# The first batch's linear solve split between VectorE and GpSimd, with VectorE's factor rows and updates in PSUM

## The chip, the cores and the metric

The kernel runs on one core of a Trainium2 chip. The metric is the device time of one execution in microseconds (us); lower is better. The comparisons are between medians of repeated executions.

## What is computed

One decoder layer over two batches of 512 tokens with 128 features, in float32: a linear attention whose state is solved against at every token, a cross attention over 154 context tokens, and a mixture of 16 experts of which 4 are weighted in; each is followed by a residual and a layer norm. What matters here is the solve. For every token and each of the 16 heads there is an 8 x 8 matrix A, a decayed sum of outer products of keys plus a diagonal, and the unit query of that token as right side:

```
h_kk = fexp * h_kk + einsum('bhi,bhj->bhij', bkt, kt)
A = h_kk + diag_lamb
qs = cg_solve(A, qt, CG_ITERS)
ot = einsum('bhi,bhij->bhj', qs, h_kv)
```

The kernel replaces the 30 conjugate gradient steps by a direct solve, Gaussian elimination without pivoting.

## The kernel before

The kernel is written engine by engine (blocks `sync`, `tensor`, `scalar`, `gpsimd`, `vector`); each engine runs its instructions in the order written, and semaphores tie them together. `step` issues an instruction and waits for its end. `tt` is a tensor-tensor step of VectorE; all of them have the line 1111.

*Layout of the solve.* A batch has 512 tokens in four blocks of 128; the token of a block is the partition. The free dimension of `M` is [row i of 8][column j of 9][g of 64]: g counts 4 blocks x 16 heads, column 8 is the right side. So 64 systems stand side by side in each partition, and each operation of the elimination works on 64 columns times a number of matrix entries. `U` (in the tile `Akk`) holds the factor rows, `tmp` the products, `rpiv` the reciprocals of the pivots, `xsol` the solution.

*Order of the stages.* For batch 0: projections and replicated products on TensorE (`front`, items "k", "q", ..., ("rep", n), ("tr", d)), recurrences over tokens by VectorE scans (`scans`, lines 1159 and 1165), transposes back to the token layout, which ScalarE copies into `M` (`states`, semaphore `m_ready`). Then VectorE runs `eliminate(0, k)` for k = 0 to 7 and `substitute(0)`. In step k it takes the reciprocal of 64 pivots (line 1204), scales row k into `U`, and for the rows below, in up to two parts, multiplies out an update into `tmp` and subtracts it from `M`. With n = 7 - k, a factor row has n + 1 entries and the updates have some n(n + 1) entries; the second part leaves out columns that are already zero. The substitution is seven pairs of a product and a subtraction, and a last product with `qinv` writes `xsol` and raises `solved`. TensorE waits for `solved`, transposes `xsol` into PSUM bank 4 (line 433), VectorE multiplies it with the value states (`outputs`, line 1229), TensorE sums heads (`head_outputs`, line 441), and then come the norm, the projection, layer norm, and cross attention of batch 0, into which VectorE weaves the products and recurrences of batch 1. When the rows `x2` of batch 0 are there, TensorE starts the expert units; VectorE's second solve and the rest of batch 1 run beside them.

*What else runs beside the first solve.* TensorE and ScalarE do `front(1)`: items "k", "q", "ksum", "zb", "zf", "qT", "gh", "qss", "g2" use PSUM banks 0 to 3 in turn (`front_bank`), and each item waits until the last reader of its bank is done. After `eliminated`, raised by the last pivot's reciprocal, TensorE does items ("rep", 0) to ("rep", 2) and three warm-up matmuls (`keep_warm`, line 370). ScalarE makes the per-head masked copies of the keys, `KS`, after `kxS_ready` (line 951), and query norms of batch 1. The context keys come from TensorE (line 596); ScalarE adds a bias into `kx` (line 934); GpSimd makes from it the tile `kxS`, a copy whose partitions 32 to 63 hold the rest left by rounding: a copy (line 1056), a memset (1057) and a subtraction (1058, both of its operands in SBUF). Behind these, GpSimd fills the value tiles `Vm` and `Vr` (lines 1061 to 1070), which the maxima step of the cross attention waits for, and later splits expert weights into two parts (lines 1081, 1083).

*Queues.* The expert weights come over SP's queue and wait for `rep_sb`; the change moves no DMA.

Of the kernel before, what the change touches and what calls it, by code (L numbers as in the profile page):

```python
# [23 lines left out]
P = 128  # L24
# [7 lines left out]
C = 154  # L32
# [21 lines left out]
def decoder_layer(nc, xTok, xT, ctxT, wqkv, wsmall, gw2, wo, cols, rowsb, xw, keysrw, b2, w1T, w2T, b1T, consts, out):  # L54
    ctx = ExitStack()
    with ctx:
# [77 lines left out]
        U = Akk[:].rearrange("p k (j g) -> p k j g", g=G)  # L134
        tmp = sb("tmp", [P, 24 * G])
# [63 lines left out]
        m_zero w4_diff w4_ready g_ready gT_ready gT_sb acc_in_ready acc_init keysq_ready key_ready kE_sb kx_ready kx_sb  # L199
        vx_ready vx_sb rc_ready ks_ready v_ready cE_ready kxS_ready ws_ready gslot_ready  # L200
        dve_chain act_chain pool_chain h_ready gelu_ready y_ready y_sb last_y_ready kept_done acc_done out_done fin_ready"""
# [20 lines left out]
        def front_bank(b, item):  # L222
            if isinstance(item, tuple):
                kind, n = item
                if b:
                    return 1 + n % 3 if kind == "rep" else (2, 3, 1, 2, 3)[n]
                return (n + 3) % 4 if kind == "rep" else (7, 4)[n % 2]
            return FRONT[1].index(item) % 4 if b else FIRST_BANKS[item]
# [132 lines left out]
        def _(pe):  # L361
# [68 lines left out]
            def solutions(b):  # L430
                pe.wait_ge(s["solved"], b + 1)
                for t in range(TB):
                    last = nc.tensor.transpose(PS[:, 4, t * P:(t + 1) * P], xsol[:, t * P:(t + 1) * P], ident)
                inc(last, "qsT_ready")
# [224 lines left out]
            pe.wait_ge(s["kx_sb"], NQ)  # L659
            pe.wait_ge(s["eliminated"], 1)  # L660
            for n in range(3):
                front(1, ("rep", n))
            keep_warm(5, 3)
# [94 lines left out]
        def _(act):  # L758
# [24 lines left out]

            def front(b):

                bank = {x: PS[:, front_bank(b, x), :] for x in FRONT[b]}
                act.wait_ge(s["k_ready"], b + 1)
                step(A(sq, bank["k"], ACT.Square), "ksq_ready")
                if b:

                    act.wait_ge(s["kv_ready"], DH * b)
                    nc.scalar.copy(kbeta, bank["k"]).then_inc(s["kcp_ready"], 1)
                act.wait_ge(s["ksum_ready"], b + 1)
                rsqrt(kinv, bank["ksum"], "kinv_ready")
                if b:
                    act.wait_ge(s["q_ready"], b + 1)
                    copy(qtok, bank["q"], "qcp_ready")
                act.wait_ge(s["zb_ready"], b + 1)
                step(A(beta, bank["zb"], ACT.Sigmoid), "beta_ready")
                act.wait_ge(s["zf_ready"], b + 1)  # L800
                step(A(fgt[:], bank["zf"], ACT.Sigmoid, bias=delta_col), "f_ready")
                act.wait_ge(s["gh_ready"], b + 1)
                copy(gateh, bank["gh"][0:DH, :], "ghc_ready")
                if b:
                    act.wait_ge(s["qt_ready"], b + 1)
                    step(A(qsq, bank["qT"], ACT.Square), "qsq_ready")
                act.wait_ge(s["g2_ready"], b + 1)
                step(A(gateT[:, b, :], bank["g2"], ACT.Sigmoid), "gate_ready")
                if not b:
                    act.wait_ge(s["qt_ready"], b + 1)  # L810
                    step(A(qsq, bank["qT"], ACT.Square), "qsq_ready")
                nc.scalar.preload_act_table_set(LNEXP)
# [71 lines left out]
            def rep_copies(b):  # L884

                act.wait_ge(s["solved"], b)
                for n in range(KEPT, NR):
                    if n == KEPT + 5:
                        act.wait_ge(s["kvec_ready"], b + 1)
                    act.wait_ge(s["rep_ready"], NR * b + n + 1)  # L890
                    copy(rep_copy(n), PS[:, front_bank(b, ("rep", n)), :], "rep_sb")
# [39 lines left out]
            def context_keys(qds):  # L931
                for qd in qds:
                    act.wait_ge(s["kx_ready"], qd + 1)
                    step(A(kx[0:96, qd, :], PS[0:96, 6 - qd % 2, 0:B * C], ACT.Identity,
                           bias=cols_sb[0:96, 3 + NQ + qd:4 + NQ + qd]), "kx_sb")
# [9 lines left out]
            front(1)  # L945

            act.wait_ge(s["kxS_ready"], 1)
            for b in range(B):
                for qd in range(NQ):
                    for a in range(4):  # L950
# [3 lines left out]
                act.wait_ge(s["act_chain"], count["act_chain"])  # L954
                copy(Kr[:, b, :, :, 0:CR].rearrange("p q a n -> p (q a) n"),
                     f(KS[:, b, :, :, P:C]).rearrange("p q a n -> p (q a) n"), "ks_ready")
            query_norms(1)
# [56 lines left out]
        def _(pool):  # L1014
# [19 lines left out]
            step(Gp.memset(M[:], 0.0), "m_zero")  # L1034
            step(Gp.memset(ctxR, 0.0))
# [19 lines left out]
            pool.wait_ge(s["kx_sb"], NQ)  # L1055
            step(Gp.tensor_copy(kxS[0:96], kx[0:96]))
            step(Gp.memset(f(kxS[96:P]), 1.0))
            step(Gp.tensor_tensor(kxS[32:64], kx[32:64], f(kxS[32:64]), ALU.subtract), "kxS_ready")
# [36 lines left out]
        def _(dve):  # L1095
# [103 lines left out]

            def eliminate(b, k, parts=range(5)):  # L1200

                n = DH - 1 - k
                if 0 in parts:
                    step(V.reciprocal(rpiv[:], M[:, k, k, :]), "eliminated" if k == DH - 1 else "dve_chain")
# [158 lines left out]
            scans(0)  # L1363
            states_copied(0)
            for k in range(DH):
                eliminate(0, k)
            substitute(0)
# [171 lines left out]
```

## Time and profile before

| | |
|---|---|
| median of 3 executions | 412.49 us (412.37 to 412.5) |
| the profiled execution's own time | 412.0 us |
| its span from first to last instruction | 409.8 us |
| TensorE matmul busy | 351.2 us (86%) |
| VectorE busy | 276.3 us (67%) |
| ScalarE busy | 203.3 us (50%) |
| GpSimd busy | 120.3 us (29%) |
| mean granted TensorE clock | 0.954 of full speed |

Busy shares are means over stages that are bound by different engines, so they say little by themselves; the stretches below tell more. A releaser in square brackets is what ended the idle time before an instruction. PE is TensorE, DVE VectorE, ACT ScalarE, POOL GpSimd, PEld the weight loads. PEclk is the granted TensorE clock, where 1.00 is 2.4 GHz and 0.50 is 1.2 GHz. Where several instructions are merged in a row, their count follows x. A matmul of float32 shows as two.

### The profile page before, as it was taken

What the parts mean: (1) busy time and instruction counts of PE and PEld (TensorE: products, weight loads), DVE (VectorE), ACT (ScalarE), POOL (GpSimd) and SP (SyncE); (2) the same over time, 40 slices, a digit from 0 to 9 for tenths busy, and PEclk for the clock granted to TensorE, in tenths of its full rate; (3) what the DMA queues carried; (4) which work ended last, traced back from release to release, by engine and by line L of the source; (5) the groups of instructions that cost most, each with busy time, mean ns of one, the idle gap of its engine ahead of it and who ended that gap; (6) DMA issues with size and microseconds to landing.
All of it is one profiled execution on the core that took longest, in us unless ns stands there. A gap on an engine that the chain in (4) does not pass through costs nothing. (4 is left out here: it accounts for less than half of the span.)

```text
span 409.8 us, 6039 instructions
## 1 busy us (share of the span) xinstructions
PE 351.2 (86%) x1990; PEld 262.0 (64%) x1990; DVE 276.3 (67%) x523; ACT 203.3 (50%) x345; POOL 120.3 (29%) x111
## 2 busy tenths in 40 slices
PE   8996700887989779999897889899999999999994
PEld 4363200332543559999766578459989999999994
DVE  3799999877999889999877785463572322313215
ACT  2572692013448474454348524674876444444442
POOL 5809600000400008635222222002242443434400
PEclk9999655889999999999999998999999999999999
DMA  6000000000320001223111110101131313223220
GB/s 186 26 2 2 0 0 0 0 0 0 83 73 2 2 1 53 76 79 103 53 52 54 51 51 16 37 2 52 53 101 57 103 51 103 87 67 103 66 63 27
DMA packets 17110, 19.82 MB, mean 48 GB/s; under 512 B 6440, under 2 KB 8384, under 8 KB 17088
## 3 DMA queue, kind: packets, MB, share of 16 engines
q1 hardware_dynamic: 17088, 19.55, 15.8%
q8 instruction: 12, 0.20, 0.2%
q14 instruction: 10, 0.08, 0.1%
HBM read 19.01 MB, written 0.52 MB: 48 GB/s over the span
## 5 line engine op out<-in xcount | busy, mean ns | idle before, releaser
L624 PEld LDWEIGHTS PS<-wrep,hid 128*128 128x128 f32 x1024 | 133.8, 192 | 11.2 <-issue 1.7
L914 ACT ACTIVATE hid<-PS,b_sb 128x512 f32<-128x512 f32 x128 | 86.9, 688 | 104.9 <-PE PS L612 104.7
L624 PE MATMUL PS<-wrep,hid 128*128 128x128 f32 x1024 | 135.2, 276 | 0.4 <-ACT hid L914 0.4
L1081 POOL TENSOR_TENSOR w1H<-wrep,onesq 128x512 fp32r<-128x512 f32 x32 | 43.5, 1358 | 248.5 <-PE PS L612 191.0
L610 PE MATMUL PS<-x2H,w1H 128*128 128x512 f32 x126 | 60.9, 483 | 0.0
L1347 DVE SCALAR_TENSOR_TENSOR x<-PS,gslot,x 128x128 f32<-128x128 f32 x56 | 15.8, 344 | 60.1 <-PE PS L624 60.1
L611 PE MATMUL PS<-x2L,w1H 128*128 128x512 f32 x126 | 49.7, 394 | 0.0
L612 PE MATMUL PS<-x2H,w1L 128*128 128x512 f32 x126 | 49.5, 393 | 0.0
L1083 POOL TENSOR_TENSOR w1L<-wrep,w1H 128x512 fp32r<-128x512 f32 x32 | 46.3, 1446 | 2.5
L416 PE MATMUL PS<-xT_sb,wrep 128*128 128x512 f32 x52 | 28.5, 659 | 21.3 <-issue 21.0
L416 PEld LDWEIGHTS PS<-xT_sb,wrep 128*128 128x128 f32 x52 | 9.8, 209 | 30.7 <-issue 29.1
L1111 DVE TENSOR_TENSOR tmp<-M,Akk 128x768 f32<-128x768 f32 (+6 forms) x22 | 27.6, 1254 | 0.8
L1263 DVE TENSOR_REDUCE nmx<-PS 128x4 f32<-128x616 f32 x32 | 24.2, 795 | 5.3 <-PE PS L477 5.3
L612 PEld LDWEIGHTS PS<-x2H,w1L 128*128 128x128 f32 x126 | 23.9, 190 | 6.0
L1111 DVE TENSOR_TENSOR M<-M,tmp 128x768 f32<-128x768 f32 (+6 forms) x22 | 25.8, 1173 | 0.8
L610 PEld LDWEIGHTS PS<-x2H,w1H 128*128 128x128 f32 x126 | 24.2, 192 | 2.6 <-issue 1.3
L611 PEld LDWEIGHTS PS<-x2L,w1H 128*128 128x128 f32 x126 | 24.3, 193 | 0.7 <-issue 0.5
L477 PE MATMUL PS<-KS,QS 96*128 96x308 f32 x64 | 17.3, 370 | 4.9 <-DVE QS L1252 2.8
L477 PEld LDWEIGHTS PS<-KS,QS 96*128 96x128 f32 x64 | 10.5, 194 | 12.3 <-DVE nmx L1263 7.0
L872 ACT ACTIVATE Pt<-PS 128x512 f32<-128x512 f32 x24 | 14.3, 598 | 7.3 <-PE PS L498 6.9
L498 PE MATMUL PS<-QS,KS 128*128 128x512 f32 x32 | 16.4, 536 | 1.0 <-ACT Pt L872 0.6
L1347 DVE SCALAR_TENSOR_TENSOR x<-PS,gates,x 128x128 f32<-128x128 f32 x32 | 9.0, 344 | 10.9 <-PE PS L624 10.8
(242 smaller groups left out, 497.5 us busy)
## 6 DMA issues: line engine op xcount, KB each, us to landing
wrep<-in_w1T SPq DMA_DIRECT2D x32, 256.0 KB, 2.8
wrep<-in_w2T SPq DMA_DIRECT2D x32, 256.0 KB, 2.6
xT_sb<-in_xT SPq DMA_DIRECT2D x2, 256.0 KB, 3.2
x_sb<-in_xTok SPq DMA_DIRECT2D x1, 512.0 KB
b_sb<-in_b1T SPq DMA_DIRECT2D x32, 2.0 KB, 2.4
out<-x_sb SPq DMA_DIRECT2D x2, 256.0 KB, 2.8
xw_sb<-in_xw SPq DMA_DIRECT2D x1, 256.0 KB, 4.2
wqkv_sb<-in_wqkv SPq DMA_DIRECT2D x1, 192.0 KB, 2.2
```

Of the source, the lines that this page charges most:

```text
L416: inc(mm(o, wrep[:, 0, n, :] if n < NK else wrep[:, 1, n - NK, :], xt, start=True, stop=True), "rep_ready")
L477: last = mm(PS[:, 4 + 2 * (n % 2) + k, 0:2 * C], QS[0:96, qd, t * P:(t + 1) * P], KS[0:96, b, qd, 2 * k:2 * k + 2, :].rearrange("p h c -> ...
L610: mm(o, w1H[:, k, blk], x2H[:, b, :], start=True, stop=False)
L611: mm(o, w1H[:, k, blk], x2L[:, b, :], start=False, stop=False)
L612: inc(mm(o, w1L[:, k, blk], x2H[:, b, :], start=False, stop=True), "h_ready")
L624: last = mm(PS[:, y_bank(u) if bank is None else bank, t * P:(t + 1) * P], hid[:, u % 2, c, t * P:(t + 1) * P], w2_sb[:, u % 2, c, :], sta ...
L914: A(hid[:, u % 2, c, :], PS[:, h_bank(b, n), :], ACT.Gelu, bias=b1_sb[:, u % 2, c:c + 1]).then_inc(s["gelu_ready"], 1)
L1081: Gp.tensor_tensor(chunks(w1H), chunks(w1_sb), bc(onesq[:], 1, FC), ALU.mult).then_inc(wh_ready[k], 1)
L1083: Gp.tensor_tensor(w1L[:, k, :], w1_sb[:, k, :], f(w1H[:, k, :]), ALU.subtract).then_inc(s["ws_ready"], 1)
L1111: step(V.tensor_tensor(o, a, c, op), name)
L1263: V.tensor_reduce(heads, tile, AX.X, ALU.max, negate=True), "mx_ready")
L1347: V.scalar_tensor_tensor(acc[:, b, t, :], PS[:, y_bank(u), t * P:(t + 1) * P], gate[:, t:t + 1], acc[:, b, t, :], ALU.mult, ALU.add).then_inc(
```

## The change

Only batch 0 is touched.

- *The split.* Of the 64 columns g, VectorE keeps the first `GV` = 44, and GpSimd eliminates and substitutes the last 20. VectorE makes the reciprocals for both: `last_pivot` releases GpSimd's step k, and VectorE waits for `last_rows` before the pivots of the next step. GpSimd writes its part of `xsol` and raises `solved_last`; TensorE waits for that before the third of the four transposes.
- *PSUM.* VectorE's factor row and reciprocals lie in bank 2 or 3 (`factor_row`), its products in banks 5 to 7 (`first_upd`), the right side and the solution in bank 4 (`first_y`). ScalarE copies each factor row to `U` in SBUF, for the substitution, and its last entry to `first_y` (`factors`); these copies stand between other work of ScalarE. VectorE waits for them (`factors_kept`) before it writes a bank again. Each tensor-tensor of VectorE's solve then has one operand in SBUF and one in PSUM.
- *Banks.* `front(1)` uses banks 0 and 1 in turn instead of 0 to 3. ("rep", 0) goes ahead of the solve's end, ("rep", 1) and ("rep", 2) wait for the last factor copies, and `keep_warm` has 2 matmuls instead of 3.
- *The key split.* ScalarE writes `kxS` directly and `kx` only in partitions 32 to 63; VectorE subtracts (`key_rows`) between the scans and the elimination; GpSimd's memset of the last partitions comes earlier. GpSimd's value tiles follow its solve.

The semaphores `kxH_ready`, `factors_ready`, `factors_kept`, `last_pivot`, `last_rows` and `solved_last` are new in the list of names.

```diff
@@ -132,6 +132,7 @@
         U = Akk[:].rearrange("p k (j g) -> p k j g", g=G)
+        GV = G - 20
         tmp = sb("tmp", [P, 24 * G])
@@ -225,7 +226,15 @@
                 return (n + 3) % 4 if kind == "rep" else (7, 4)[n % 2]
-            return FRONT[1].index(item) % 4 if b else FIRST_BANKS[item]
+            return FRONT[1].index(item) % 2 if b else FIRST_BANKS[item]
+        def factor_row(k):
+            row = PS[:, 2 + k % 2, 0:(DH - k) * GV].rearrange("p (j g) -> p j g", g=GV)
+            return row, PS[:, 2 + k % 2, DH * GV:(DH + 1) * GV]
+        first_y = PS[:, 4, 0:DH * GV].rearrange("p (i g) -> p i g", g=GV)
+        first_upd = PS[:, 5:8, :].rearrange("p b n -> p (b n)")
@@ -430,6 +439,8 @@
                 for t in range(TB):
+                    if b == 0 and t == GV // H:
+                        pe.wait_ge(s["solved_last"], 1)
                     last = nc.tensor.transpose(PS[:, 4, t * P:(t + 1) * P], xsol[:, t * P:(t + 1) * P], ident)
@@ -657,10 +668,12 @@
             pe.wait_ge(s["kx_sb"], NQ)
+            front(1, ("rep", 0))
+            pe.wait_ge(s["factors_kept"], DH - 1)
+            for n in range(1, 3):
+                front(1, ("rep", n))
             pe.wait_ge(s["eliminated"], 1)
-            for n in range(3):
-                front(1, ("rep", n))
-            keep_warm(5, 3)
+            keep_warm(5, 2)
             solutions(0)
@@ -781,6 +794,14 @@
+            def factors(ks):
+                for k in ks:
+                    row, _ = factor_row(k)
+                    act.wait_ge(s["factors_ready"], k + 1)
+                    copy(U[:, k, k:DH - 1, 0:GV], row[:, 0:DH - 1 - k, :], "act_chain")
+                    copy(first_y[:, k, :], row[:, DH - 1 - k, :], "factors_kept")
             def front(b):
@@ -795,6 +816,7 @@
                     copy(qtok, bank["q"], "qcp_ready")
+                    factors(range(0, 1))
                 act.wait_ge(s["zb_ready"], b + 1)
@@ -804,6 +826,7 @@
                     step(A(qsq, bank["qT"], ACT.Square), "qsq_ready")
+                    factors(range(1, 2))
                 act.wait_ge(s["g2_ready"], b + 1)
@@ -884,6 +907,7 @@
                 act.wait_ge(s["solved"], b)
+                act.wait_ge(s["solved_last"], b)
                 for n in range(KEPT, NR):
@@ -931,8 +955,10 @@
                     act.wait_ge(s["kx_ready"], qd + 1)
-                    step(A(kx[0:96, qd, :], PS[0:96, 6 - qd % 2, 0:B * C], ACT.Identity,
-                           bias=cols_sb[0:96, 3 + NQ + qd:4 + NQ + qd]), "kx_sb")
+                    A(kxS[0:96, qd, :], PS[0:96, 6 - qd % 2, 0:B * C], ACT.Identity,
+                      bias=cols_sb[0:96, 3 + NQ + qd:4 + NQ + qd]).then_inc(s["kxH_ready"], 1)
+                    step(A(kx[32:64, qd, :], PS[32:64, 6 - qd % 2, 0:B * C], ACT.Identity,
+                           bias=cols_sb[32:64, 3 + NQ + qd:4 + NQ + qd]), "kx_sb")
@@ -943,18 +969,22 @@
             front(1)
+            query_norms(1)
...
                 for qd in range(NQ):
+                    if b == 0 and qd:
+                        factors((range(2, 3), range(3, 4), range(4, 6))[qd - 1])
                     for a in range(4):
...
                 act.wait_ge(s["act_chain"], count["act_chain"])
+                if b == 0:
+                    factors(range(6, DH - 1))
                 copy(Kr[:, b, :, :, 0:CR].rearrange("p q a n -> p (q a) n"),
                      f(KS[:, b, :, :, P:C]).rearrange("p q a n -> p (q a) n"), "ks_ready")
-            query_norms(1)
             head_squares(0)
@@ -1032,6 +1062,7 @@
             step(Gp.memset(M[:], 0.0), "m_zero")
+            step(Gp.memset(f(kxS[96:P]), 1.0))
             step(Gp.memset(ctxR, 0.0))
@@ -1052,10 +1083,24 @@
-            pool.wait_ge(s["kx_sb"], NQ)
-            step(Gp.tensor_copy(kxS[0:96], kx[0:96]))
-            step(Gp.memset(f(kxS[96:P]), 1.0))
-            step(Gp.tensor_tensor(kxS[32:64], kx[32:64], f(kxS[32:64]), ALU.subtract), "kxS_ready")
+            pool.wait_ge(s["m_ready"], NM)
+            Ml, Ul, GL, LT = M[:, :, :, GV:], U[:, :, :, GV:], G - GV, (DH - 1) * GV
+            for k in range(DH):
+                n = DH - 1 - k
+                pool.wait_ge(s["last_pivot"], k + 1)
+                step(Gp.tensor_tensor(Ul[:, k, k:, :], Ml[:, k, k + 1:, :], bc(rpiv[:, GV:], 1, n + 1), ALU.mult))
+                if n:
+                    upd = tmp[:, LT:LT + n * (n + 1) * GL].rearrange("p (i j g) -> p i j g", i=n, j=n + 1)
+                    step(Gp.tensor_tensor(upd, bc(Ml[:, k, k + 1:DH, :], 2, n + 1), bc(Ul[:, k, k:, :], 1, n), ALU.mult))
+                    step(Gp.tensor_tensor(Ml[:, k + 1:, k + 1:, :], Ml[:, k + 1:, k + 1:, :], upd, ALU.subtract), "last_rows")
+            yl = Ul[:, :, DH - 1, :]
+            for j in range(DH - 1, 0, -1):
+                upd = tmp[:, LT:LT + j * GL].rearrange("p (i g) -> p i g", i=j)
+                step(Gp.tensor_tensor(upd, Ul[:, 0:j, j - 1, :], bc(yl[:, j, :], 1, j), ALU.mult))
+                step(Gp.tensor_tensor(yl[:, 0:j, :], yl[:, 0:j, :], upd, ALU.subtract))
+            pool.wait_ge(s["qinv_ready"], 1)
+            step(Gp.tensor_tensor(xsol[:].rearrange("p (g i) -> p i g", i=DH)[:, :, GV:], yl,
+                                  bc(qinv[:, 0, GV:], 1, DH), ALU.mult), "solved_last")
             pool.wait_ge(s["vx_sb"], 1)
@@ -1197,11 +1242,51 @@
+            def key_rows():
+                dve.wait_ge(s["kx_sb"], NQ)
+                dve.wait_ge(s["kxH_ready"], NQ)
+                tt(kxS[32:64], kx[32:64], f(kxS[32:64]), ALU.subtract, "kxS_ready")
+            def eliminate_first(k):
+                n = DH - 1 - k
+                row, rp = factor_row(k)
+                if k:
+                    dve.wait_ge(s["last_rows"], k)
+                step(V.reciprocal(rpiv[:, GV:], M[:, k, k, GV:]), "last_pivot")
+                if k == DH - 1:
+                    row, rp = first_y[:, k:, :], PS[:, 4, DH * GV:(DH + 1) * GV]
+                    dve.wait_ge(s["factors_kept"], k)
+                elif k >= 2:
+                    dve.wait_ge(s["factors_kept"], k - 1)
+                step(V.reciprocal(rp, M[:, k, k, 0:GV]), "eliminated" if k == DH - 1 else "dve_chain")
+                tt(row, M[:, k, k + 1:, 0:GV], bc(rp, 1, n + 1), ALU.mult)
+                cut = k + 1 + (n // 2 if n >= 4 else n)
+                for i0, i1 in ((k + 1, cut), (cut, DH)):
+                    ni, nj = i1 - i0, DH + 1 - i0
+                    if not ni:
+                        continue
+                    upd = first_upd[:, 0:ni * nj * GV].rearrange("p (i j g) -> p i j g", i=ni, j=nj)
+                    tt(upd, bc(M[:, k, i0:i1, 0:GV], 2, nj), bc(row[:, i0 - 1 - k:, :], 1, ni), ALU.mult,
+                       "factors_ready" if i1 == DH else "dve_chain")
+                    tt(M[:, i0:i1, i0:, 0:GV], M[:, i0:i1, i0:, 0:GV], upd, ALU.subtract)
+            def substitute_first():
+                for j in range(DH - 1, 0, -1):
+                    upd = tmp[:, 0:j * GV].rearrange("p (i g) -> p i g", i=j)
+                    tt(upd, U[:, 0:j, j - 1, 0:GV], bc(first_y[:, j, :], 1, j), ALU.mult)
+                    tt(first_y[:, 0:j, :], first_y[:, 0:j, :], upd, ALU.subtract)
+                dve.wait_ge(s["qinv_ready"], 1)
+                tt(xsol[:].rearrange("p (g i) -> p i g", i=DH)[:, :, 0:GV], first_y,
+                   bc(qinv[:, 0, 0:GV], 1, DH), ALU.mult, "solved")
             def eliminate(b, k, parts=range(5)):
...
                 if 0 in parts:
-                    step(V.reciprocal(rpiv[:], M[:, k, k, :]), "eliminated" if k == DH - 1 else "dve_chain")
+                    step(V.reciprocal(rpiv[:], M[:, k, k, :]))
                     tt(U[:, k, k:, :], M[:, k, k + 1:, :], bc(rpiv[:], 1, n + 1), ALU.mult)
@@ -1361,10 +1446,11 @@
             scans(0)
+            key_rows()
             states_copied(0)
             for k in range(DH):
-                eliminate(0, k)
-            substitute(0)
+                eliminate_first(k)
+            substitute_first()
             outputs(0)
```

## Rows read from the trace of the kernel before

**Rows 1.** The chain that ended last, by engine: shares of the span.
```profile
PE 41%; DVE 2%; ACT 1%; issue 0%; ACTq 0%; DVEq 0%
```

**Rows 2.** Busy time by stretch: start:end, length, busy us (count) of each engine, PEclk, DMA.
```profile
20.00:40.00 20.00, 16.14 (x74) 9.56 (x72) 19.88 (x21) 9.60 (x21) 8.98 (x9) 1.00 0.01 2
40.00:79.00 39.00, 15.32 (x29) 5.83 (x30) 37.02 (x53) 19.93 (x47) 7.77 (x16) 0.61 0.00 0
79.00:175.00 96.00, 82.32 (x401) 51.03 (x402) 85.54 (x114) 46.59 (x84) 21.21 (x12) 0.98 0.12 34
175.00:215.00 40.00, 38.22 (x255) 32.11 (x253) 35.75 (x63) 18.28 (x28) 14.08 (x10) 1.00 0.22 67
```

**Rows 3.** VectorE in order of time: start us, length us, engine, line, operation, out<-in.
```profile
39.99 0.55 DVE L1204 RECIPROCAL rpiv<-M 128x64 f32<-128x64 f32 x1
...
43.10 1.90 DVE L1111 TENSOR_TENSOR M<-M,tmp 128x1536 f32<-128x1536 f32 x1
...
77.73 1.08 DVE L1111 TENSOR_TENSOR xsol<-Akk,qinv 128x512 f32<-128x512 f32 x1
```

**Rows 4.** VectorE's groups by shape from 40 to 79 us: busy us, mean ns.
```profile
L1204 DVE RECIPROCAL rpiv<-M 128x64 f32<-128x64 f32 x8 | 4.4, 552 | 0.3
...
L1111 DVE TENSOR_TENSOR tmp<-M,Akk 128x1536 f32<-128x1536 f32 x1 | 1.8, 1757 | 0.0
...
L1111 DVE TENSOR_TENSOR Akk<-M,rpiv 128x512 f32<-128x512 f32 x1 | 0.7, 692 | 0.0
...
L1111 DVE TENSOR_TENSOR tmp<-Akk 128x64 f32<-128x64 f32 x1 | 0.2, 225 | 0.0
```

**Rows 5.** VectorE in order of time: a reciprocal of 4 columns.
```profile
218.03 0.18 DVE L1320 RECIPROCAL wsum<-wsum 128x4 f32<-128x4 f32 x1
```

**Rows 6.** VectorE in order of time: a product with one operand in PSUM.
```profile
31.08 0.69 DVE L1159 TENSOR_TENSOR x<-hid,PS 128x512 f32<-128x512 f32 x1
```

**Rows 7.** All engines in order of time: batch 1's outputs beside GpSimd.
```profile
204.58 4.87 DVE L1229 TENSOR_TENSOR Akv<-Akv,PS 128x512 f32<-128x512 f32 x8 [0.82 <-PE PS L433]
...
205.44 1.29 POOL L1081 TENSOR_TENSOR w1H<-wrep,onesq 128x512 fp32r<-128x512 f32 x1 [6.02 <-PE PS L612]
```

**Rows 8.** GpSimd in order of time: tensor-tensors of 16 and of 512 columns.
```profile
19.36 0.22 POOL L1051 TENSOR_TENSOR rcL<-rcomb,rcH 128x16 fp32r<-128x16 f32 x1
...
106.31 1.28 POOL L1081 TENSOR_TENSOR w1H<-wrep,onesq 128x512 fp32r<-128x512 f32 x1 [57.51 <-DMA wrep<-in_w1T]
```

**Rows 9.** ScalarE in order of time: a copy, and the first work after the solve.
```profile
40.05 0.59 ACT L792 COPY hid<-PS 128x512 f32<-128x512 f32 x1 [5.37 <-DVE Akv L1165]
...
86.48 0.63 ACT L841 ACTIVATE osq<-og 128x512 f32<-128x512 f32 x1 [22.30 <-DVE og L1111]
```

**Rows 10.** All engines in order of time: the last scans of batch 0.
```profile
31.69 1.39 DVE L1165 TENSOR_TENSOR_SCAN Akv<-fgt,hid 128x512 f32<-128x512 f32 x1
...
33.26 2.78 POOL L1058 TENSOR_TENSOR Osb<-Pt,Osb 32x1232 fp32r<-32x1232 f32 x1
...
33.58 3.54 DVE L1165 TENSOR_TENSOR_SCAN Akv<-fgt,x 128x512 f32<-128x512 f32 x1
...
37.62 1.21 DVE L1165 TENSOR_TENSOR_SCAN Akv<-fgt,x 128x512 f32<-128x512 f32 x1
```

**Rows 11.** Busy time by stretch, as in rows 2, for the granted clock.
```profile
71.00:74.00 3.00, 2.90 (x4) 1.38 (x5) 2.80 (x6) 0.00 (x0) 0.00 (x0) 0.50 0.00 0
79.00:87.00 8.00, 5.75 (x20) 1.38 (x20) 6.74 (x11) 0.52 (x1) 0.00 (x0) 1.00 0.00 0
88.50:91.50 3.00, 2.89 (x6) 1.42 (x7) 2.09 (x4) 1.21 (x2) 0.00 (x0) 0.50 0.00 0
```

**Rows 12.** All engines in order of time, in the second solve.
```profile
183.78 1.52 POOL L1081 TENSOR_TENSOR w1H<-wrep,onesq 128x512 fp32r<-128x512 f32 x1 [3.40 <-PE PS L612]
184.19 1.92 DVE L1111 TENSOR_TENSOR tmp<-M,Akk 128x768 f32<-128x768 f32 x1
```

**Rows 13.** TensorE in order of time: the head outputs of batch 0.
```profile
80.37 5.23 PE L441 MATMUL PS<-Akv,const_sb 128*32 128x512 f32 x16 [0.85 <-DVE Akv L1229]
```

More of the change, by code:

```diff
@@ L198, in decoder_layer @@
         ox_sb xt_ready on_ready onT_ready onT_sb xy_ready x2_ready x2T_ready x2H_ready x2L_ready lg_ready xsq_ready
-        m_zero w4_diff w4_ready g_ready gT_ready gT_sb acc_in_ready acc_init keysq_ready key_ready kE_sb kx_ready kx_sb
+        m_zero w4_diff w4_ready g_ready gT_ready gT_sb acc_in_ready acc_init keysq_ready key_ready kE_sb kx_ready kxH_ready kx_sb
         vx_ready vx_sb rc_ready ks_ready v_ready cE_ready kxS_ready ws_ready gslot_ready
-        dve_chain act_chain pool_chain h_ready gelu_ready y_ready y_sb last_y_ready kept_done acc_done out_done fin_ready"""
+        dve_chain act_chain pool_chain factors_ready factors_kept last_pivot last_rows solved_last h_ready gelu_ready y_ready y_sb last_y_ready kept_done acc_done out_done fin_ready"""
         s = {n: sem(n) for n in names.split()}
```

## The prediction

> **What bounds the kernel now.** I read the chain that ended last first. It holds only the last 187 us and is TensorE nearly throughout [rows 1]; it says nothing of the first half, where this change lies. So I go to busy time by stretch [rows 2]. The reader is to see that the bound changes hands: from 20 to 40 us VectorE is busy 19.88 of 20 us (the scans of batch 0), from 40 to 79 us 37.02 of 39 us with 53 instructions (the first solve) while TensorE works 15.3 us, ScalarE 19.9 us and GpSimd 7.8 us; from 79 to 175 us VectorE (85.5 of 96) and TensorE (82.3) share the work in one line of dependences; from 175 us on TensorE runs the expert units almost without a gap (38.2 of 40). The TensorE stream after 175 us starts when the x2 rows of batch 0 are there, and these hang on the first solve through outputs, attention and the second scans. So a microsecond cut from the stretch 20 to 79 us moves everything behind it. That is how the profile's 41% "TensorE" goes with a solve that no TensorE work hides.
>
> The solve runs from 39.99 us to the end of its last instruction at 78.81 us [rows 3]: 38.82 us, all VectorE, in sequence. Its groups by shape [rows 4] give a price: a tensor-tensor of 64 columns takes 225 ns, of 512 692 ns, of 1536 1757 ns, so 1.042 ns a column and 0.158 us fixed; 37.1 us busy in 38.82 leaves 0.034 us between two. Counting the code, the solve works 374 blocks of 64 columns: 36 in the factor rows, 2 x 137 in the updates, 2 x 28 in the substitution, 8 at the end. 23,936 x 1.042 ns = 24.94 us, 45 tensor-tensors x 0.192 = 8.64, eight reciprocals x (0.552 + 0.034) = 4.69, and 0.39 for the strided last one (1.08 against 0.69) give 38.66; the measured span is 0.16 above, of which 0.14 is one update stretched to 1.90 us [rows 3]. The model can be trusted for the other width.
>
> **The change, part by part.** (a) VectorE's solve at 44 columns. 374 x 44 x 1.042 ns = 17.15 us; 45 x 0.192 = 8.64; the last one's stride 0.27. Reciprocals are now two a step: 4 columns take 0.18 and 64 take 0.55 [rows 4, 5], so 6.2 ns a column; 44 take 0.43, 20 take 0.28, with gaps 0.78 a step, 6.22 us for eight (1.5 more than now). Sum 32.28 us. I put nothing on operands in PSUM: a product of one SBUF and one PSUM operand with 512 columns takes 0.69 us, as from SBUF alone [rows 4, 6], and eight in a row take 4.87 us [rows 7]. A VectorE write to PSUM has no row; nearest are those reads, 0.61 to 0.69 us against 0.69, so from -0.08 to +0.08 us on 34 writes, -2.7 to +2.7 us if all were at an end. I take 0.
>
> A table in the Trainium skill, VectorE: DVE Perf Modes, section on the TRN2 errata, gives an instruction that reads PSUM 62 cycles more than one that reads SBUF, 65 ns; on the 45 new tensor-tensors that read it that would make 2.9 us, and a gain by so much less (rival 3 holds that case). The equal 0.69 us above speaks against it here.
>
> (b) GpSimd's 20 columns. Its tensor-tensors of 512 columns take 1.28 us alone and those of 16 take 0.22 us [rows 8]: 2.14 ns a column, 0.19 fixed, some 0.08 between two. Per step it works a row of 20(n+1) columns and two updates of 20n(n+1), n = 7 to 0. Step 0: 2400 columns, 5.1 + 3 x 0.27 = 5.9 us, behind the pivot (0.28) and a crossing of engines each way (0.1): 6.4 us against VectorE's own 0.78 + 0.56 + 2 x 1.29 + 2 x 1.11 = 6.14. Step 1: 1820 columns, 5.1 against 5.1. Step 2: 4.0 against 4.2, and further on VectorE is longer by 0.2 to 0.4 us a step. So VectorE waits about 0.25 us in step 0 and hardly later. In the end GpSimd does a row, 14 instructions with 1120 columns and a last one: 7.1 us behind the last pivot, while VectorE needs 7.1 us from the start of that step, so solved_last comes 0.4 us after solved. Two of the four transposes run in that time; 0.15 us remains. Path: 32.28 + 0.25 + 0.15 = 32.7 us against 38.8, a gain of 6.1.
>
> (c) ScalarE's copies of the factor rows. Seven pairs, each 0.2 to 0.45 us by a copy of 512 at 0.59 [rows 9], stand between its own work. It has room: it idles 22.3 us before the first work after the solve [rows 9]. But it now waits inside front(1) for row 0, some 5 us after the solve's start, and the sigmoids, the squares and the 32 key scalings queue behind that. Counting through, copy k is done at 6, 12, 19, 21, 23, 24 and 26 us of the solve, while steps 2 to 6 need the one before last at 11, 16, 19, 22, 24 us and step 7 all at 25.8. Nearly all is in time; I charge 0.2 us at step 7, and 1 us is the bad end. Front(1) on two banks makes TensorE and ScalarE alternate; who needs beta and the gates does so 13 us after the solve, so this costs nothing.
>
> (d) The split of the keys moves. GpSimd's three instructions at 30.7 to 36.0 us go. The rows to see are [rows 10]: the scan at 33.58 lasts 3.54 us where its neighbour takes 1.21, exactly while GpSimd reads two SBUF operands from 33.26 to 36.04; another takes 1.39. That returns 2.33 + 0.18 = 2.5 us. VectorE does the subtraction itself, 1232 columns, 1.48 us, on the path. ScalarE writes each key tile once more, 0.5 us each; two of them stand before TensorE's rep 10, whose reader, the product at 31.08 us [rows 6], comes straight behind it; I charge 0.2 us. Net gain 0.8 us. The moved memset delays lamb and w3 by 1.2 us, before their readers.
>
> (e) The value tiles Vm and Vr follow the solve, some 5 us of GpSimd, under the outputs; their reader is the maxima step, 40 us later. One warm-up matmul goes and two replicated products come later, when rows are free: TensorE has about 8 half-products from 26 us of the solve on, by the granted clock half at 1.2 GHz and half at 2.4 [rows 11], done 1 to 2 us before the solution.
>
> Sum: 6.1 - 0.2 + 0.8 = 6.7 us. Against the profiled execution's own 412.0 us (span 409.8 and 2.2 around it) 405.3; against the median of 412.49, **405.8 us**.
>
> **Why the two engines may run side by side.** Rows against: the stretched scan, and in the second solve an update of 768 columns takes 1.92 us instead of 0.96 beside a GpSimd product that reads SBUF [rows 12]. All of these have two SBUF operands. The row for it: the eight outputs with one PSUM operand take 4.87 us while GpSimd works from 205.44 us on, at an unstretched 1.29 us [rows 7]. In the changed solve every VectorE instruction has one SBUF operand. What only inference carries is the PSUM write.
>
> **Rivals.** 1, *the lock stays* (slower): if instructions with a PSUM operand were held up as those with two in SBUF, GpSimd's 37 instructions (8720 columns, 25.7 us) would lie between VectorE's; 6 us pass under reciprocals, so the solve takes about 52 us, and the time is 425. It decides against the change once over 6.7 of the 25.7 us, a quarter, block VectorE. The eight outputs [rows 7] speak against it. Chance 0.05.
> 2, *GpSimd is the bound*: its views here have four dimensions and runs of 20 columns, not rows of 128 to 512. Its chain is 13.2 us fixed plus 8.72 us a ns; from 2.2 ns it sets the pace; at 2.6 ns 35.9 us, time 409; from 3.0 ns it is no better than now. Chance 0.14 for a remaining gain, 0.03 for a loss.
> 3, *waits and PSUM cost more*: ScalarE 1 us late, or +0.06 us on each PSUM instruction: 408.5. Chance 0.06.
> 4, *TensorE is at 1.2 GHz for the head outputs*. It is at 2.4 from 79 to 87 us now and at 1.2 from 88.5 to 91.5 after a pause at 86 us [rows 11]; the new pause of 1 to 2 us before the solution could bring that forward. A pair takes 0.65 us (5.23 us for eight, [rows 13]) against VectorE's 0.61 [rows 7], twice that at half speed; over 3 us it costs 1.7 us: 407.5. Chance 0.04.
> That the split does nothing is excluded: 20 of 64 columns leave VectorE in any case.
>
> **How the numbers follow.** The forecast, 403.0 to 407.6, has 0.68; 0.04 lies below it. The range takes in rivals 3 and 4 and most of 2, and the cheap end of the PSUM write: 402.9 to 409.3. About 0.2% (0.8 us) is what a measurement can tell from no change. Slower: rival 1, the bad end of 2: 0.08. Within 0.2%: 0.03. Faster: 0.89.
>
> **What would show it.** Right: solve near 32.7 us; the scans at 1.21 us each; GpSimd's step 0 near 5.9 us, 1120 columns at 2.5 us; VectorE's 1056 columns at 1.26; no stretched instruction while both work. Wrong: a VectorE update of 1056 columns over 1.4 us (lock or PSUM), VectorE idle before reciprocals in steps 2 to 6 (rival 2), or idle "until ScalarE" (3), matmuls of the head outputs over 0.6 us (4).

## The result: 405.3 us, 1.6% faster, and the profile after

| | before | after |
|---|---|---|
| median (executions) | 412.5 us (412.37 to 412.57, 4) | 405.31 us (404.02 to 408.78, 4) |
| profiled execution, its span | 412.0, 409.8 us | 405.71, 403.2 us |
| TensorE, VectorE, ScalarE, GpSimd busy | 86, 67, 50, 29% | 88, 67, 52, 34% |

The ratio of after to before is 0.984 (95% interval 0.981 to 0.988). The forecast was 405.8 us, with the range 402.9 to 409.3; time and sign are right. One execution in this study, of e8 (410.85 us), was in a slower state of the chip and is left out of its ratio. What follows asks whether the terms are right too. They are, but for the place of one wait and the price of one rival; and three effects of 0.6 to 1.6 us each, which I did not have in the sum, nearly cancel each other.

The stretches answer to [rows 2], shifted by what was gained. Columns: start:end, length, busy us (count) of TensorE, its weight loads, VectorE, ScalarE, GpSimd; granted clock; DMA share; GB/s.

```profile
20.00:40.00 20.00, 14.53 (x68) 8.69 (x67) 19.22 (x24) 12.65 (x28) 2.99 (x7) 0.98 0.01 2
40.00:72.00 32.00, 18.97 (x32) 6.43 (x32) 28.75 (x58) 21.61 (x59) 24.63 (x37) 0.59 0.00 0
72.00:168.00 96.00, 81.50 (x404) 50.89 (x405) 86.69 (x115) 46.85 (x85) 25.83 (x31) 1.00 0.11 34
168.00:208.00 40.00, 38.36 (x255) 32.10 (x254) 34.67 (x62) 19.06 (x29) 14.03 (x11) 1.00 0.23 67
```

In the second row VectorE and GpSimd are busy together, 28.75 and 24.63 of 32 us; before, it was 37.02 and 7.77 of 39. The other rows keep their shape. The chain that ended last still shows only TensorE's expert units, as in [rows 1], and still says nothing of the stretch that was changed:

```profile
PE 42%; DVE 2%; ACT 1%; issue 0%; ACTq 0%; DVEq 0%
```

VectorE in order of time, around and in the solve (start us, length us, engine, line, operation, out<-in; in brackets the idle time before and what ended it):

```profile
30.51 0.69 DVE L1204 TENSOR_TENSOR x<-hid,PS 128x512 f32<-128x512 f32 x1 [0.61 <-PE PS L425]
...
32.83 1.22 DVE L1210 TENSOR_TENSOR_SCAN Akv<-fgt,x 128x512 f32<-128x512 f32 x1
...
36.91 1.43 DVE L1156 TENSOR_TENSOR Osb<-Pt,Osb 32x1232 fp32r<-32x1232 f32 x1
38.38 0.28 DVE L1257 RECIPROCAL rpiv<-M 128x20 f32<-128x20 f32 x1
38.69 0.44 DVE L1263 RECIPROCAL PS<-M 128x44 f32<-128x44 f32 x1
...
41.02 1.25 DVE L1156 TENSOR_TENSOR M<-M,PS 128x1056 f32<-128x1056 f32 x1
...
44.72 0.28 DVE L1257 RECIPROCAL rpiv<-M 128x20 f32<-128x20 f32 x1 [0.23 <-POOL M L1095]
...
58.13 0.44 DVE L1263 RECIPROCAL PS<-M 128x44 f32<-128x44 f32 x1 [0.37 <-ACT PS L782]
...
70.48 0.79 DVE L1156 TENSOR_TENSOR xsol<-PS,qinv 128x352 f32<-128x352 f32 x1
72.10 4.87 DVE L1314 TENSOR_TENSOR Akv<-Akv,PS 128x512 f32<-128x512 f32 x8 [0.82 <-PE PS L444]
```

GpSimd at its side, in order of time, the first step and the end of its solve:

```profile
38.82 0.52 POOL L1091 TENSOR_TENSOR Akk<-M,rpiv 128x160 f32<-128x160 f32 x1 [13.64 <-DVE rpiv L1257]
39.42 2.56 POOL L1094 TENSOR_TENSOR tmp<-M,Akk 128x1120 f32<-128x1120 f32 x1
42.06 2.55 POOL L1095 TENSOR_TENSOR M<-M,tmp 128x1120 f32<-128x1120 f32 x1
...
70.31 0.23 POOL L1099 TENSOR_TENSOR tmp<-Akk 128x20 f32<-128x20 f32 x1
...
70.93 0.53 POOL L1102 TENSOR_TENSOR xsol<-Akk,qinv 128x160 f32<-128x160 f32 x1
```

The solve now runs from 38.38 to 71.27 us: 32.89 us, against 38.82 in [rows 3]. VectorE idles in it twice, 0.23 us for GpSimd behind step 0 and 0.37 us for ScalarE's copy in step 4. Without these two it is 32.29 us. GpSimd ends at 71.46, 0.19 us behind VectorE, and that delays nothing: the outputs follow `solved` by 0.83 us, and did so by 0.82 before.

*Where the 6.6 us between the two spans went.* The table takes the start of certain VectorE instructions in both traces; the last column is what the part between this and the mark above contributed.

| mark | before | after | part |
|---|---|---|---|
| first product of the first scans | 14.53 | 13.78 | -0.75 |
| first pivot | 39.99 | 38.38 | -0.86 |
| end of VectorE's solve | 78.81 | 71.27 | -5.93 |
| outputs | 79.63 | 72.10 | +0.01 |
| residual of the attention | 92.39 | 84.24 | -0.62 |
| x2 rows of batch 1 | 291.91 | 283.68 | -0.08 |
| end of the span | 409.8 | 403.2 | +1.63 |

Three of these parts, -0.75, -0.62 and +1.63, stand in no line of the prediction. The first is the start of the program: in the ten traces of this study the first product comes between 13.70 and 14.64 us, and in two traces of the same kernel, after and e1, at 13.78 and 14.64. The other two are TensorE's clock, taken up below.

### The profile page after: what moved, and what is told of

Same layout as the page of the kernel before. It is cut to its first block and busy times, and to the rows that moved or that the text cites. A ratio compares the mean times of both kernels' runs of the same rounds, so it can differ in the third digit from the quotient of the medians.

```text
span 403.2 us, 6125 instructions
## 1 busy us (share of the span) xinstructions
PE 353.0 (88%) x1988; PEld 262.4 (65%) x1988; DVE 268.5 (67%) x532; ACT 208.6 (52%) x363; POOL 136.5 (34%) x146
## 5 line engine op out<-in xcount | busy, mean ns | idle before, releaser
L488 PEld LDWEIGHTS PS<-KS,QS 96*128 96x128 f32 x64 | 10.6, 196 | 12.2 <-DVE nmx L1348 7.1
L1156 DVE TENSOR_TENSOR tmp<-M,Akk 128x768 f32<-128x768 f32 (+6 forms) x11 | 16.7, 1519 | 0.4
L1156 DVE TENSOR_TENSOR M<-M,tmp 128x768 f32<-128x768 f32 (+6 forms) x11 | 15.7, 1428 | 0.4
```

Of the source, the lines that this page charges most:

```text
L488: last = mm(PS[:, 4 + 2 * (n % 2) + k, 0:2 * C], QS[0:96, qd, t * P:(t + 1) * P], KS[0:96, b, qd, 2 * k:2 * k + 2, :].rearrange("p h c -> ...
L1156: step(V.tensor_tensor(o, a, c, op), name)
```

## Experiments

**e4: VectorE's solve in PSUM, no split.** This tests the cost of PSUM operands by itself. VectorE keeps all 64 columns, with its rows and products in PSUM as after the change. GpSimd does nothing in the solve. Rows of 64 columns leave no space in a bank for the reciprocals, so these stay in SBUF.

```diff
-        GV = G - 20
+        GV = G
...
-            return row, PS[:, 2 + k % 2, DH * GV:(DH + 1) * GV]
+            return row, rpiv[:]
```

> The changed kernel with all 64 columns on VectorE, its rows and products still in PSUM, GpSimd out of the solve. Theory: PSUM operands cost VectorE nothing and gain nothing, the solve takes 38.7 us, the time is 411.0. Rival: PSUM operands are cheaper, as the 1056-column products' 1.25 us hint; then the solve is under 38.2 us and the time under 410.5; or dearer, then above 411.5.

Measured: 412.12 us (409.57 to 413.18, 10 executions), ratio 0.999 (0.996 to 1.002); the solve 39.06 us. VectorE's groups by shape (busy us, mean ns, idle us before):

```profile
L1136 DVE TENSOR_TENSOR PS<-M,PS 128x1536 f32<-128x1536 f32 x1 | 1.8, 1761 | 0.0
L1136 DVE TENSOR_TENSOR M<-M,PS 128x1536 f32<-128x1536 f32 x1 | 1.8, 1753 | 0.0
...
L1136 DVE TENSOR_TENSOR PS<-M,rpiv 128x512 f32<-128x512 f32 x1 | 0.7, 701 | 0.0
```

An update that reads PSUM and writes SBUF takes 1753 ns, against 1757 of [rows 4] for the same width in SBUF alone; a factor row of 512 written to PSUM takes 701 against 692. A product that both reads and writes PSUM takes 1761. So a read gives about 4 ns back and a write costs about 9 (6 to 9 in the narrower rows); together they come to some 4 ns more. The bound of 80 ns on each write was far too wide, and the 0 that I took is right. What is above 38.7 us in this solve is one wait for ScalarE:

```profile
69.39 0.55 DVE L1240 RECIPROCAL rpiv<-M 128x64 f32<-128x64 f32 x1 [0.39 <-ACT PS L780]
```

The table in the Trainium skill, VectorE: DVE Perf Modes, section on the TRN2 errata, gives 62 cycles more to an instruction that reads PSUM, 65 ns by an estimate from that page's 0.96 GHz. The measurement decides against it for this instruction: at equal width 4 ns less, and not 65 ns more. PSUM alone brings nothing, either; its use must be something else.

The median of 412.12 us lies above the 411.5 that I had named as the sign of dearer PSUM operands. The trace doesn't bear that reading out. The profiled execution (412.11 us) has a span of 408.8 us, 1.0 less than before, in which the moved key split gives 0.86; but it has 3.3 us outside its span, where the one before has 2.2. Its outputs also start 1.28 us behind the solve and not 0.82, by TensorE's clock (see e8).

**e3: the split, with VectorE's operands in SBUF.** The same 44 and 20 columns, but factor rows and right side in `U`, reciprocals in `rpiv`, products in a tile `upd_v` of their own in SBUF; ScalarE copies no factors.

```diff
-                row, rp = factor_row(k)
+                row, rp = U[:, k, k:, 0:GV], rpiv[:, 0:GV]
...
-                    upd = first_upd[:, 0:ni * nj * GV].rearrange("p (i j g) -> p i j g", i=ni, j=nj)
+                    upd = upd_v[:, 0:ni * nj * GV].rearrange("p (i j g) -> p i j g", i=ni, j=nj)
```

> The changed kernel with VectorE's factor rows, products and right side in SBUF, and so without ScalarE's copies. Theory (tensor-tensors of VectorE with two SBUF operands and those of GpSimd exclude each other): some 26 us of VectorE and 25 us of GpSimd lie behind each other, the solve takes 46 to 50 us, the time is 419 to 423, slower than before. Rival (PSUM does not matter): the solve stays at 33 us and the time at 405.

Measured: 418.86 us (418.0 to 419.14), ratio 1.016 (1.013 to 1.019); the solve 46.59 us, in the 46 to 50 us that the theory of taking turns gave. VectorE and GpSimd in order of time, step 0:

```profile
40.24 2.72 POOL L1088 TENSOR_TENSOR tmp<-M,Akk 128x1120 f32<-128x1120 f32 x1
...
40.58 3.50 DVE L1150 TENSOR_TENSOR upd_v<-M,Akk 128x1056 f32<-128x1056 f32 x1
...
43.04 3.46 POOL L1089 TENSOR_TENSOR M<-M,tmp 128x1120 f32<-128x1120 f32 x1
...
44.11 3.51 DVE L1150 TENSOR_TENSOR M<-M,upd_v 128x1056 f32<-128x1056 f32 x1
...
47.65 1.07 DVE L1150 TENSOR_TENSOR upd_v<-M,Akk 128x880 f32<-128x880 f32 x1
```

The rows are to be read crosswise. VectorE's product should take 1.25 us; it ends at 44.08, that is 1.12 us after GpSimd's product has ended at 42.96. GpSimd's subtraction, issued at 43.04, should take 2.55 us; it ends at 46.50, 2.4 us after VectorE's product. VectorE's next one ends at 47.62, 1.1 us after that. The two engines take turns by whole instructions. The last row, beside an idle GpSimd, is unstretched. The same 1056 columns take 1.25 us in the kernel after, while GpSimd's 1120 columns take 2.56 us beside them. So the split saves only with one of VectorE's operands in PSUM: without PSUM it costs 7.8 us in the solve, with it it gives 5.9. It is also what rival 1 would have looked like, in a milder form (46.6 us, not 52).

The Trainium skill, SBUF — State Buffer, section "SBUF: two separate sides", tells of a port pair that VectorE with two SBUF inputs and GpSimd hold one at a time, each for a whole instruction. The trace agrees, by the four stretched rows here and by the absence of any in the solve of the kernel after.

**e2: the split of the keys moved, nothing else**, in the kernel before.

```diff
-            pool.wait_ge(s["kx_sb"], NQ)
-            step(Gp.tensor_copy(kxS[0:96], kx[0:96]))
-            step(Gp.memset(f(kxS[96:P]), 1.0))
-            step(Gp.tensor_tensor(kxS[32:64], kx[32:64], f(kxS[32:64]), ALU.subtract), "kxS_ready")
...
+                tt(kxS[32:64], kx[32:64], f(kxS[32:64]), ALU.subtract, "kxS_ready")
```

> The kernel before with the key split alone moved (ScalarE writes both tiles, VectorE subtracts). Theory: two stretched scans come back (2.5 us), the subtraction costs 1.48 us and the wait for the replicated product 0.6 us, net 0.4 to 0.8 us faster, some 411.9. Rival: all of the 1.6 us by which the solve of the changed kernel starts earlier is from this part: 410.9.

Measured: 411.51 us (410.35 to 412.95, 10 executions), ratio 0.9976 (0.9956 to 0.9996). From the first product to the first pivot there are 24.60 us, against 25.46 before: 0.86 us, just above the 0.4 to 0.8 that I expected and far from the rival's 1.6. The solve is 38.70 us, 0.12 less than before, because its first subtraction is no longer stretched to the 1.90 us of [rows 3].

**e5 and e6: 16 and 24 columns for GpSimd** in place of 20, to see which engine sets the pace. (e6 also moves GpSimd's products in `tmp`, where there would be no space.)

```diff
-        GV = G - 20
+        GV = G - 16
```

> GpSimd takes 16 columns, VectorE 48. Theory (at 20 the two engines are level, VectorE sets the pace from step 2 on): VectorE works 374 x 4 columns more at 1.04 ns, 1.6 us, and no longer waits 0.24 us in step 0; the solve takes 34.1 to 34.3 us, some 1.3 us more than with 20. Rival (GpSimd's hand-overs set the pace): the solve gets shorter or stays at 32.9 us.

> GpSimd takes 24 columns, VectorE 40; its elimination products begin at the start of the scratch tile for want of room. Theory: GpSimd's chain of 13.2 us fixed plus 10,464 columns at 2.12 ns is 35.4 us, so the solve takes 35 to 36 us and VectorE idles before most pivots. Rival (VectorE's own work is the bound at every split near 20): the solve falls by 1.5 us to 31.3 us.

Measured: 407.24 us (405.8 to 407.6), ratio 0.986 (0.983 to 0.990), with 16, and 407.15 us (406.73 to 408.04), 0.988 (0.984 to 0.991), with 24. The solves are 33.93 and 34.64 us. With 16 VectorE never waits; the model of the prediction gives 33.8 us for 48 columns, and the 34.1 to 34.3 us that I expected were a little too much. With 24 it waits for GpSimd ahead of five pivots, of which the first three are:

```profile
46.27 0.30 DVE L1257 RECIPROCAL rpiv<-M 128x24 f32<-128x24 f32 x1 [1.72 <-POOL M L1095]
...
52.18 0.30 DVE L1257 RECIPROCAL rpiv<-M 128x24 f32<-128x24 f32 x1 [1.15 <-POOL M L1095]
...
56.78 0.30 DVE L1257 RECIPROCAL rpiv<-M 128x24 f32<-128x24 f32 x1 [0.65 <-POOL M L1095]
```

and the outputs start 1.68 us behind its own end, because GpSimd ends later still, 35.7 us behind the first pivot (expected: 35 to 36). Of the three splits, 20 is the best by the solve: 32.8 to 32.9 against 33.9 us and 34.6 with 0.9 behind it. The ratios of the times overlap and don't separate the three.

**e8: no warm-up matmuls before the solution**, to price the clock at the head outputs (rival 4).

```diff
             pe.wait_ge(s["eliminated"], 1)
-            keep_warm(5, 2)
             solutions(0)
```

> The changed kernel without the two warm-up matmuls ahead of the solution's transposes. They stand in idle time, so a theory without the clock says no change. Theory (the clock): TensorE then pauses 3 us before the solution, the granted clock is 0.5 while it transposes and sums the heads, the eight head outputs take 8 to 10 us instead of 5.2 and the time is 2 to 4 us more.

Measured: 406.14 us as the median of all four (404.5 to 410.85), ratio 0.983 (0.979 to 0.988), not to be told from after. TensorE in order of time, and the stretch from 71 to 79 us with its clock in the third column from the end:

```profile
71.80 1.09 PE L444 MATMUL PS<-const_sb,xsol 128*128 128x128 f32 x4 [3.20 <-DVE xsol L1155]
73.74 5.23 PE L452 MATMUL PS<-Akv,const_sb 128*32 128x512 f32 x16 [0.85 <-DVE Akv L1313]
```
```profile
71.00:79.00 8.00, 6.32 (x20) 2.13 (x20) 6.13 (x10) 0.08 (x1) 4.66 (x22) 0.59 0.00 0
```

The clock did what was expected: around the idle 3.20 us and up to 77.5 us the granted clock is 0.50, which is 1.2 GHz; the 0.59 is a mean with the last 1.5 us at 1.00. The four transposes take 1.09 us; in the kernel after they take 0.66. But the 16 matmuls of the head outputs take 5.23 us together, as at 2.4 GHz, though 12 of them fall at 0.50 (73.74 to 77.50 us). A single one is twice as long (median 1060 ns, against 604 in the kernel after), but they overlap each other, and their VectorE partner sets the pace, eight products in 4.87 us. e4 had the same by chance, its stretch granted 0.53: 1.11 us for the transposes and

```profile
79.79 5.32 PE L450 MATMUL PS<-Akv,const_sb 128*32 128x512 f32 x16 [0.85 <-DVE Akv L1291]
```

The outputs start 1.35 us behind the solution, and not 0.83. So the price of that clock is 0.5 us; the 2 to 4 us that I expected, with 8 to 10 us for the head outputs, are refuted, and so is the 1.7 us of rival 4.

**e7: two waits mended.** The wait for TensorE at 30.51 us in the kernel after is for the product ("rep", 10), which on TensorE stands behind the last context keys. The wait for ScalarE in step 4 is for the copy of row 2, which stands behind a table load and four key scalings. Both move by one place.

```diff
-                elif item == ("tr", 2):
+                elif item == ("rep", 10):
                     context_keys(range(2, NQ))
...
-                    factors(range(1, 2))
+                    factors(range(1, 3))
...
-                        factors((range(2, 3), range(3, 4), range(4, 6))[qd - 1])
+                        factors((range(3, 4), range(4, 5), range(5, 6))[qd - 1])
```

> The changed kernel with two waits taken out that its profile shows: the last two context-key products of TensorE go behind the replicated product 10, and ScalarE copies factor row 2 before the second gate instead of after the first key scalings. Theory: VectorE's 0.3 to 0.6 us before that product and 0.3 to 0.4 us in step 4 go, 0.6 to 1.0 us in all, so the solution is there by 71 us and the time about 0.7 us under the changed kernel's. Rival: ScalarE or TensorE gives it back in the next wait, or the clock's stretches hide it: no difference.

Measured: 404.22 us (402.76 to 405.66), ratio 0.981 (0.978 to 0.985). The way from the first product to the first pivot is 24.11 us (24.60), the solve 32.55 (32.89), and one wait of VectorE is left in it:

```profile
44.17 0.28 DVE L1257 RECIPROCAL rpiv<-M 128x20 f32<-128x20 f32 x1 [0.24 <-POOL M L1095]
```

It beats the kernel before. Against the kernel after, 0.83 us less on the path is what the trace shows; the intervals of the two ratios overlap, so the medians alone don't show it. The two profiled spans (400.7 and 403.2 us) differ by 2.5 us, but 1.55 of that is no merit of the edit: e7 has no stretch of lowered clock near 240 us (see the sum, below).

**e1: the kernel after again.**

> The changed kernel itself, to see how far its executions lie apart. Theory (the clock): in the profiled execution the work up to 288 us ran 8.2 us ahead of the kernel before and then lost 1.6 us while the granted clock was 0.5 to 0.7; where such stretches fall differs between executions, so times lie from about 404.0 (no such stretch) upward, with the solve itself at 32.9 us in each. Rival (the solve): the solve's own length varies, as GpSimd and VectorE meet in other orders; then the profile's solve is more than 0.3 us off 32.9.

Measured: 405.82 us (405.12 to 406.0), ratio 0.985 (0.983 to 0.988); solve 32.79 us, first product to first pivot 24.60. The solve repeats within 0.1 us, so the rival, that it varies by over 0.3, falls. It is the same kernel with another placing of the clock. From 287 to 293 us, in e1:

```profile
287.00:293.00 6.00, 6.00 (x43) 5.40 (x43) 4.92 (x24) 4.50 (x6) 2.84 (x2) 1.00 0.24 70
```

and in the profiled execution of after:

```profile
287.00:293.00 6.00, 6.00 (x31) 5.39 (x30) 5.49 (x23) 4.24 (x6) 2.82 (x2) 0.72 0.27 89
```

TensorE is busy all the time in both, with 43 matmuls in the one and 31 in the other. e1 had started 0.86 us later and had lost 0.7 us at the attention projection; the two spans are 403.1 and 403.2 us.

## Why the prediction was right, point by point

**(a) VectorE's solve at 44 columns: 32.28 us predicted, 32.29 measured** (32.89 less the two waits). The price by width of [rows 4] carried over: 1056 columns 1.25 us (1.26 by the rule), 20 and 44 reciprocals 0.28 and 0.44 us (0.28 and 0.43). PSUM at 0 is right by e4; rival 3's 0.06 us on each instruction is excluded.

**(b) GpSimd's 20 columns.** 20 columns take 0.23 us and 1120 take 2.56: 2.12 ns a column and 0.19 fixed; I had 2.14 and 0.19. Its runs of 20 columns in four dimensions cost nothing, so rival 2 falls. The wait in step 0 is 0.23 us (0.25), hardly any later, as said. `solved_last` comes 0.19 us late, not 0.4, and the 0.15 us charged for it are 0.

**(c) ScalarE's copies: 0.2 us charged, 0.37 measured, and in another place.** I charged 0.2 us at step 7. Step 7 has no wait, its last copy is done 0.1 us before VectorE's reciprocal starts; step 4 has a wait of 0.37 us (0.26 in e1), for the copy of row 2. What failed in the count is copy 2: 19 us into the solve, wanted at 19 us, and so without slack, but with no charge. VectorE wanted it 19.4 us in; it was done 19.65 us in. Copy 1 was late already: 13.3 us in, where the count had 12. In order of time, ScalarE's part:

```profile
49.84 0.57 ACT L782 COPY hid<-PS 8x512 f32<-8x512 f32 x1 [3.11 <-PE PS L416]
...
53.68 0.60 ACT L831 ACTIVATE gateT<-PS 128x512 f32<-128x512 f32 x1 [2.02 <-PE PS L419]
54.30 1.28 ACT L835 ACT_TABLE_LOAD   x1
...
56.23 1.36 ACT L980 ACTIVATE KS<-Osb,const_sb 128x154 fp32r<-128x154 f32 x4
57.50 0.32 ACT L782 COPY Akk<-PS 128x220 f32<-128x220 f32 x1
57.85 0.18 ACT L782 COPY PS<-PS 128x44 f32<-128x44 f32 x1
```

Ahead of the copies (the last two rows) ScalarE idled 3.11 and 2.02 us for products of front(1) on TensorE, then loaded a table and did four key scalings. I had written that the alternation of TensorE and ScalarE on two banks costs nothing, since the readers of front(1)'s results come late. But the copies stand in the same queue of ScalarE behind this alternation, so its pauses make them late. e7, with row 2's copy ahead of the gate, has no such wait. The pauses were long in part by the clock: the two products before the 3.11 us took 2.08 and 1.68 us, most of it at a granted 0.50, where a product like the first takes 1.02 us at 1.00 (at 32.40 us). How much of the delay that is, no run separates.

**(d) The split of the keys: 0.8 predicted, 0.86 measured** (e2 and after alike). Both terms can be read, on either side of the product that reads ("rep", 10), at 31.08 us in [rows 6] and at 30.51 us after. From there to the first pivot it is 8.91 us before and 7.87 after: 1.04 us, where 2.5 - 1.48 = 1.02 was predicted. The scans that took 1.39 and 3.54 us in [rows 10] take 1.22 and the subtraction 1.43. From the first product to that one it is 16.55 us before and 16.73 after: 0.18 us, where 0.2 was charged for the second write of ScalarE. Both times the product comes late by TensorE: in all traces with the moved keys but e7's it starts 16.73 or 16.74 us behind the first. In e7, where the last context keys no longer stand ahead of ("rep", 10), it is 16.28 and there is no wait. In the kernel before it came 0.16 us behind its turn (the products before it are 1.71 us apart), so a part of this wait was there already. That kernel also has a stretched first scan (1.56 us), where the kernel after has 1.22; the product gains nothing by it, as it waits for TensorE.

**(e) Value tiles and warm-ups: 0, and 0 was seen.** GpSimd's tiles end 5 us behind the solve, under the outputs. Four transposes take 0.66 us, at 2.4 GHz.

**The sum.** Predicted 6.1 - 0.2 + 0.8 = 6.7 us. By the marks the parts that the change touches gave 5.93 + 0.86 = 6.79 us. This is the number to hold against the 6.7. The 32.9 us from the first pivot to the solution (32.7 and 0.2 predicted, 32.89 measured) are hit with some luck: the 0.15 us charged for `solved_last` fell away and ScalarE cost 0.17 more. That the spans differ by 6.6 and the medians by 7.2 is partly luck, of three kinds, which I had not put into the range by name:
- *Start*: 13.70 to 14.64 us to the first product.
- *Attention projection*: [rows 11] have 1.2 GHz from 88.5 to 91.5 us. The eight matmuls there took 1.77 us; after they take 1.16. The way from the outputs to the attention's residual is 12.76 us before and 12.14 after, and in the other traces either 12.1 to 12.2 (e3, e4, e5, e7, e8) or 12.8 to 13.0 (e1, e2, e6). It is no merit of the change: e1, the same kernel, is among the longer ones. Where the low clock is at the head outputs, as in e4 and e8, it isn't at the projection.
- *Tail*: from the x2 rows of batch 1 to the end of the span, 117.9 to 118.0 us in before, e1, e2, e4 and e6, and 119.5 to 119.7 us in after, e3, e5, e7 and e8. The latter have a stretch of lowered clock between 283 and 304 us, the former have none. It costs 1.6 us. The same shows earlier: eight traces, before and after among them, have such a stretch between 237 and 249 us, e3 and e7 have none, and from the attention's residual to the x2 rows of batch 1 the eight take 199.3 to 199.5 us and these two 197.8 to 197.9.

**The rivals.** 1 (the lock stays) is refuted by the kernel after, and e3 shows how it looks. 2 (GpSimd is the bound) holds from 24 columns on (e6), not at 20. 3 shows as 0.37 us of ScalarE and no PSUM; its 408.5 us were the price of the PSUM half alone, as 1 us of ScalarE would have made 406.8. 4 didn't occur in the profiled execution of after, and its price was mis-sized, 1.7 us for 0.5: I multiplied TensorE's 0.65 us a pair by two, though [rows 13] hold 5.23 us for 16 matmuls while VectorE feeds them at 0.61 us a product, so their length was VectorE's and not the clock's. Its sign, matmuls over 0.6 us, was badly set too: they have a median of 604 ns at 2.4 GHz.

## What to carry to other kernels

An elementwise stage that bounds alone can be shared with GpSimd if each VectorE instruction reads at most one operand from SBUF; put factors or products in PSUM for that, which itself cost at most 9 ns an instruction here, but needed copies by a third engine. Choose the share so that the largest step balances, and count every result that a third engine now owes with a margin: here a copy counted as just in time was late. Price a lower clock only for matmuls that aren't paced by another engine, and before a microsecond is read from two spans, look whether the stretches of lowered clock lie alike in both.

## What the runs showed of the hardware

- VectorE beside GpSimd: 1056 columns in 1.25 us with one operand in PSUM, 3.50 us with both in SBUF; GpSimd's 1120 columns 2.56 and 3.46 us. Both engines are stretched.
- In e4 a VectorE row written to PSUM costs 9 ns more than one written to SBUF (701, 692 ns at 512 columns), an update that reads PSUM 4 ns less (1753, 1757 ns at 1536), a product that does both 4 ns more (1761).
- Head outputs paced by VectorE: 16 matmuls in 5.23 us at 2.4 GHz and, mostly at 1.2 GHz, in 5.23 us (e8), though a single one goes from 604 to 1060 ns.
- TensorE's clock can fall while TensorE is busy. In the kernel after, a half-microsecond after 288 us and one before it:

```profile
288.50:289.00 0.50, 0.50 (x5) 0.50 (x4) 0.46 (x3) 0.48 (x2) 0.50 (x1) 0.50 0.00 0
287.50:288.00 0.50, 0.50 (x5) 0.41 (x4) 0.43 (x4) 0.00 (x0) 0.00 (x0) 1.00 0.00 0
```

It is busy for 0.50 of 0.50 us in both, at 0.50 of full speed in the first row and at 1.00 in the second, and for 6.23 of the 6.25 us from 281.75 to 288.00. Among its matmuls in that time are 12 of 16 columns and 8 of 16 partitions; no run shows whether that matters. Why five of the ten traces have such a stretch and five don't stays open.
